# Sums of GIN 2 by a scan on transposed rows, hidden rows kept in SBUF, one bias moved, gathers that skip a row

### What does this kernel compute?

```python
def _gin_conv(x, src, dst, wa, ba, wb, bb):
    agg = jax.ops.segment_sum(x[src], dst, num_segments=N_NODES)
    h = x + agg
    h = jnp.maximum(h @ wa + ba, 0.0)
    return h @ wb + bb
h = _gin_conv(x, src, dst, w1a, b1a, w1b, b1b)      # GIN 1: 128 -> 64 -> 64
h = jnp.maximum(h, 0.0)
h = _gin_conv(h, src, dst, w2a, b2a, w2b, b2b)      # GIN 2: 64 -> 256 -> 256
x = _layernorm(x + h @ wl + bl)                     # w2b @ wl is folded: 256 -> 128
...
x = _layernorm(x + relational_gcn(x))               # gathers x[src]
x = _layernorm(x + gcn(x))                          # gathers x[src]
x = _layernorm(x + three_gat_layers(x))             # each gathers h[src]
```

### Which lines change?

GIN 1 leaves its hidden features transposed in the first 64 partitions of msgs, whose chunks it has read by then, and still stores them to DRAM for the gathers; VectorE also adds the bias row bc to the rows xd and they are stored back. GIN 2 transposes the gathered rows into PSUM and sums them with the scan; it adds the transposed rows from SBUF. The selection matrix, selection matmuls, carries, the load of hs, the copy of the transposed sums and the bias add leave GIN 2. Sources that are no real row now point to 1 << 20 in place of row SLOTS, and all gathers by row_i get a bounds check that skips them; the rings of GIN 2 and of the relational stage are cleared first (1024 and 2048 elements a partition, on GpSimd).

```diff
-        nc.gpsimd.memset(rows[:].rearrange("p a b o -> p (a b o)"), SLOTS).then_inc(blank, 1)
+        nc.gpsimd.memset(rows[:].rearrange("p a b o -> p (a b o)"), SKIP).then_inc(blank, 1)
...
+    def hidden(self, g):
+        t = self.msgs[0:H].rearrange("p (g c) f -> p g (c f)", c=G4)
+        if isinstance(g, int):
+            return t[:, g, 0:GN]
+        return t[:, bass.ds(g, 1), 0:GN].rearrange("p o f -> p (o f)")
... GIN 1, SyncE
+                        wait(sp, s["dve_b"], i - UN + 1)
                         sp.dma_start(xd[:, u], self.slots(self.xd, k, u)).then_inc(arrived[u], 16)
...
+                    if live(k, u, 3, AG):
+                        w = (u - 3) % 2
+                        sp.wait_ge(s["dve_b"], i - 2)
+                        sp.dma_start(self.slots(self.xd, k, u, 3), xb[:, w]).then_inc(outb[w], 16)
... GIN 1, ScalarE
-                        wait(act, s["pe_h"], i - 5)
-                        nc.scalar.activation(ht[:, u % 2], p_b[0:H, :], ACT.Relu, bias=self.b1b[:]).then_inc(s["act_b"], 1)
+                        nc.scalar.activation(self.hidden(i - 4), p_b[0:H, :], ACT.Relu, bias=self.b1b[:]).then_inc(s["act_b"], 1)
... GIN 1, VectorE, after the copy of p_r to et_c and before the copy of p_h to h1
+                    if live(k, u, 2, AG):
+                        dve.wait_ge(arrived[(u - 2) % UN], 16 * (k + (0 if u < 2 else 1)))
+                        self.stored(dve, outb, k, u, 2)
+                        nc.vector.tensor_tensor(xb[:, u % 2], xd[:, (u - 2) % UN], self.each(self.bc[:]), ALU.add).then_inc(s["dve_b"], 1)
... GIN 2, GpSimd
-                self.ring_gather(nc, pool, sb, sem, self.row_i, self.t2, H, ring, garr, s["summed"])
+                nc.gpsimd.memset(ring[:].rearrange("p a b c -> p (a b c)"), 0.0).then_inc(s["blank"], 1)
+                pool.wait_ge(s["blank"], 1)
+                self.ring_gather(nc, pool, sb, sem, self.row_i, self.t2, H, ring, garr, s["pe_t"], 1,
+                                 bounds_check=SLOTS + NPAD - 1, oob_is_err=False)
... GIN 2, TensorE
-                    sums(0)
-                    if live(k, u, 3, AG):
-                        self.hold(pe, (s["dve_r"], i - 2), (s["act_t"], i - 3))
+                    if live(k, u, 1, AG):
+                        v, w = (u - 1) % UN, (u - 1) % 2
+                        self.hold(pe, (garr[v], 16 * G4 * (k + (0 if u < 1 else 1))), (s["dve_s"], i - 2))
                         for j in range(G4):
-                            t = nc.tensor.transpose(p_t[0:H, j * D:(j + 1) * D], r[:, (u - 3) % 2, j, :], self.ident[:])
+                            t = nc.tensor.transpose(p_t[0:H, w, j * D:(j + 1) * D], ring[:, v, j, :], self.ident[:])
                         t.then_inc(s["pe_t"], 1)
-                    sums(1)
                     second(0)
-                    sums(2)
+                    second(1)
                     first(0)
-                    sums(3)
+                    second(2)
                     first(1)
-                    for j in range(1, G4):
-                        second(j)
+                    second(3)
... GIN 2, ScalarE
-                    carry(1)
-                    if live(k, u, 3, AG):
-                        act.wait_ge(s["pe_t"], i - 2)
-                        wait(act, s["pe_c"], 2 * (i - 3))
-                        nc.scalar.activation(rt[:], p_t[0:H, :], ACT.Copy).then_inc(s["act_t"], 1)
-                    carry(2)
+                    rectify(0)
                     norm((0, 1))
-                    carry(3)
-                    rectify(0)
-                    carry(4)
+                    rectify(1)
                     norm((2, 3))
-                    rectify(1)
... GIN 2, VectorE
+                        nc.vector.tensor_tensor_scan(at[:, w], fl[0:H, f], p_t[0:H, w], start, ALU.mult, ALU.add).then_inc(s["dve_s"], 1)
...
-                        nc.vector.tensor_tensor(r[:, w].rearrange("p a b -> p (a b)"), p_s[w][:, 0:G4 * H],
-                                                hs[:, (u - 2) % UN].rearrange("p a b -> p (a b)"), ALU.add).then_inc(s["dve_r"], 1)
-                    if live(k, u, 5, AG):
-                        dve.wait_ge(s["dve_y"], i - 4)
-                        link.put(nc.vector.tensor_tensor(y[:, v], y[:, v], self.each(self.bc[:]), ALU.add))
-                    if live(k, u, 0, AG):
-                        wait(dve, s["summed"], (i - 1) * G4)
-                        self.select_group(m[:, u % 2], k, u, 0).then_inc(s["dve_m"], 1)
+                        nc.vector.tensor_tensor(rt[:, u % 2], self.hidden(i - 2), at[:, u % 2], ALU.add).then_inc(s["dve_r"], 1)
... relational stage, GpSimd
+                nc.gpsimd.memset(ring[:].rearrange("p a b c -> p (a b c)"), 0.0).then_inc(blank, 1)
...
-                        self.gather_group(pool, k, u, AG, self.row_i, stage, staged, self.t3, ring, D, garr, freed)
+                        self.gather_group(pool, k, u, AG, self.row_i, stage, staged, self.t3, ring, D, garr, freed,
+                                          bounds_check=SLOTS + NPAD - 1, oob_is_err=False)
... GAT, stage over the nodes, GpSimd
-                self.resident_gather(self.row_i, self.th[layer], XW, got)
+                self.resident_gather(self.row_i, self.th[layer], XW, got, bounds_check=SLOTS + NPAD - 1, oob_is_err=False)
```

More of the change, by code:

```diff
@@ L39 @@
 BIG = 1e30
+SKIP = 1 << 20
 UN = 4
@@ L398, in _ @@
                 sp.dma_start(self.where.rearrange("(p t) o -> p (t o)", p=128), deg_tmp[:]).then_inc(gone, 16)
+                sp.dma_start(self.msgs[0:1, :, D:XW], self.t4[SLOTS:SLOTS + 8, :].rearrange("a f -> (a f)")[0:4 * CHUNKS]
+                             .rearrange("(o c f) -> o c f", o=1, f=4)).then_inc(gone, 16)
                 for n in range(2):
@@ L403, in _ @@
                 sp.dma_start(self.flags.rearrange("(p k) -> p k", p=ROWP), goes16[:]).then_inc(gone, 16)
-                sp.wait_ge(gone, 64)
+                sp.wait_ge(gone, 80)
                 sp.wait_ge(loaded, 16 * n_loads)
@@ L926, in wait_sums, with ring_gather @@
         dve.wait_ge(carried, min(n + 1, AG - 1) * G4 + (G4 - 1 if n == AG - 1 else 0) if isinstance(n, int) else (n + 1) * G4)
-    def ring_gather(self, nc, pool, sb, sem, idx, table, width, ring, arrived, summed, count=AG):
+    def ring_gather(self, nc, pool, sb, sem, idx, table, width, ring, arrived, freeing, per, count=AG, **bound):
         stage = sb("g_stage", [128, UN, G4], I32)
@@ L934, in freed @@
             def freed(k, u):
-                return ((summed, (UN * k + u - UN + 1) * G4),)
-            self.gather_group(pool, k, u, count, idx, stage, staged, table, ring, width, arrived, freed)
+                return ((freeing, (UN * k + u - UN + 1) * per),)
+            self.gather_group(pool, k, u, count, idx, stage, staged, table, ring, width, arrived, freed, **bound)
         steps(pool, count, 0, step)
@@ L969, in phase_gin1 @@
             xd = sb("xd", [128, UN, G4, D]); fl = sb("fl", [128, UN, GN], BF16)
-            at = sb("at", [D, 2, GN]); rt = sb("rt", [D, 2, GN]); ha = sb("ha", [H, GN]); ht = sb("ht", [H, 2, GN])
+            at = sb("at", [D, 2, GN]); rt = sb("rt", [D, 2, GN]); ha = sb("ha", [H, GN]);
+            xb = sb("xb", [128, 2, G4, D])
             h1 = sb("h1", [128, 2, G4, H])
@@ L980, in phase_gin1 @@
             arrivede = [sem(f"arrivede{u}") for u in range(UN)]
-            out2 = [sem(f"out2_{u}") for u in range(2)]
+            out2 = [sem(f"out2_{u}") for u in range(2)]; outb = [sem(f"outb_{u}") for u in range(2)]
             names = ("pe_t", "pe_x", "pe_e", "pe_r", "pe_a", "pe_b", "pe_h", "act_e", "act_a", "act_b", "dve_s", "dve_r", "dve_e",
                      "dve_h", "fin", "root", "least", "blank", "first_e", "last_e", "mix", "pe_rows", "rows4", "pe_ends",
-                     "runs", "pe_in", "fixed", "pe_cols")
+                     "runs", "pe_in", "fixed", "pe_cols", "dve_b")
             s = {n: sem(n) for n in names}
@@ L1024, in _ @@
                 self.all_stored(sp, out2, AG)
+                self.all_stored(sp, outb, AG)
             @block.tensor
@@ L1072, in step @@
                         for j in range(G4):
-                            t = nc.tensor.transpose(p_h[:, j * H:(j + 1) * H], ht[:, (u - 5) % 2, j * D:(j + 1) * D], self.ident[0:H, 0:H])
+                            t = nc.tensor.transpose(p_h[:, j * H:(j + 1) * H], self.hidden(i - 5)[:, j * D:(j + 1) * D], self.ident[0:H, 0:H])
                         t.then_inc(s["pe_h"], 1)
@@ L1220, in phase_gin2 @@
         with ctx:
-            ring = sb("ring", [128, UN, G4, H]); hs = sb("hs", [128, UN, G4, H]); xd = sb("xd", [128, UN, G4, D])
-            m = sb("m", [128, 2, G4, 128]); r = sb("r", [128, 2, G4, H]); rt = sb("rt", [H, GN])
+            ring = sb("ring", [128, UN, G4, H]); xd = sb("xd", [128, UN, G4, D]); fl = sb("fl", [128, UN, GN], BF16)
+            at = sb("at", [H, 2, GN]); rt = sb("rt", [H, 2, GN])
```

(67 more changed lines are left out.)

### Where does the old version spend its time?

The page is one execution under the profiler, slowest core; times in us unless marked ns, Lnnn a source line. Parts: engine busy times, 40 slices in busy tenths (PEclk is TensorE's granted clock), DMA queues, the critical chain, the costliest instruction groups (busy, mean ns, idle before and its releaser), DMA issues. The chain is left out here.

```text
span 4170.4 us, 87571 instructions
## 1 busy us (share of the span) xinstructions
PE 3329.0 (80%) x20707; PEld 2572.5 (62%) x20707; DVE 2564.5 (61%) x9508; ACT 2475.3 (59%) x6301; POOL 2412.6 (58%) x2826
## 2 busy tenths in 40 slices
PE   4999999970588699888858889367992789987984
PEld 2555555540345366544447789366991789986884
DVE  2888888760433356589958944387444966666442
ACT  1888888760122166656646667267662868875663
POOL 3776555667677277477758757500772037704776
PEclk9999999985797699999979999678995999995555
DMA  2556666850344244445536679455992669953331
GB/s 68 181 186 201 206 208 206 151 117 0 98 128 112 63 116 136 118 128 159 161 119 194 201 253 300 125 167 180 296 294 72 197 206 282 279 190 115 116 124 51
DMA packets 426877, 677.97 MB, mean 163 GB/s; under 512 B 80997, under 2 KB 161406, under 8 KB 426744
## 3 DMA queue, kind: packets, MB, share of 16 engines
q1 hardware_dynamic: 352344, 554.56, 41.9%
q0 software_dynamic: 74400, 121.87, 11.7%
HBM read 384.90 MB, written 295.47 MB: 163 GB/s over the span
## 5 line engine op out<-in xcount | busy, mean ns | idle before, releaser
L535 POOL DMA_INDIRECT msgs<-t_gat,row_i x600 | 578.8, 965 | 685.6 <-POOLq L123 489.4
L527 POOL DMA_INDIRECT de_g_ring<-in_x,de_g_stage_x x200 | 195.2, 976 | 169.9 <-DMA t_xd<-de_g_ring 121.4
L1651 PEld LDWEIGHTS n_p_q<-mean_col,n_sq 128*128 128x128 f32 x2352 | 289.3, 193 | 0.0
L1651 PE MATMUL n_p_q<-mean_col,n_sq 128*128 128x1 f32 x2352 | 281.8, 241 | 0.0
L2272 POOL DMA_INDIRECT out_rows<-a_res,a_stage x200 | 197.2, 986 | 96.6 <-issue 88.9
L1108 ACT ACTIVATE g_tr<-g_p_e 128x512 f32<-128x512 f32 x50 | 29.9, 597 | 373.4 <-PE g_p_e L1057 373.4
L535 POOL DMA_INDIRECT msgs<-in_x,src_i x200 | 212.1, 1060 | 65.1 <-issue 65.1
L572 POOL DMA_INDIRECT t_where<-de_g_stage_id,de_g_stage_own x200 | 197.0, 985 | 89.7 <-issue 50.2
L527 POOL DMA_INDIRECT g_g_rows<-t_where,g_g_stage x200 | 201.2, 1006 | 82.4 <-issue 47.6
L527 POOL DMA_INDIRECT g_ring<-t_h,g_g_stage x200 | 200.0, 1000 | 77.2 <-issue 48.5
L1490 PE MATMUL rg_p_b<-bases,rg_gt 128*128 128x512 f32 x400 | 207.3, 623 | 44.9 <-DVE rg_mg L1596 42.4
(11 more groups left out here) (400 smaller groups left out, 10002.4 us busy)
## 6 DMA issues: line engine op xcount, KB each, us to landing
n_h<-t_gat SPq DMA_DIRECT2D x294, 264.0 KB
t_gat<-n_hn SPq DMA_DIRECT2D x196, 264.0 KB
t_x<-de_x SPq DMA_DIRECT2D x196, 256.0 KB
a_h<-t_gat SPq DMA_DIRECT2D x150, 264.0 KB
t_gat<-a_hn SPq DMA_DIRECT2D x100, 264.0 KB
t_gat<-de_h SPq DMA_DIRECT2D x98, 264.0 KB
g_xd<-t_xd SPq DMA_DIRECT2D x100, 256.0 KB
n_x<-t_x SPq DMA_DIRECT2D x98, 256.0 KB
```

Source lines behind the costliest of these rows:

```text
L527: nc.gpsimd.indirect_dma_start(out=ring[:, u, j, 0:width], out_offset=None, in_=table, in_offset=bass.IndirectOffsetOnAxis(ap=stage[:, u, ...
L535: self.nc.gpsimd.indirect_dma_start(out=self.msgs[:, c, 0:width], out_offset=None, in_=table, in_offset=bass.IndirectOffsetOnAxis(ap=idx[: ...
L1651: last = self.nc.tensor.matmul(p_q[:, j:j + 1], sq[:, j * D:(j + 1) * D], self.mean_col[:], start=True, stop=True)
```

### What were the times without the change?

| what | us |
|---|---|
| median of three runs | 4162.07 |
| profiled execution, device time | 4172.08 |
| its span in the profile | 4170.4 |
| busy: PE, DVE, ACT, POOL | 3329.0, 2564.5, 2475.3, 2412.6 |
| GIN 1, 1100 to 1150: PE, DVE, POOL busy of 50 | 40.37, 19.67, 36.31 (granted clock 1.00) |
| GIN 1, 1350 to 1400: PE, DVE, POOL busy of 50 | 46.80, 17.21, 8.84 (granted clock 0.69) |
| GIN 2, 1600 to 1650: PE, DVE, ACT, POOL busy of 50 | 49.65, 32.99, 33.70, 36.84 (granted clock 1.00) |
| GIN 2's selection matmuls, first to last start | 1441.2 to 1738.8 |
| their busy time from 1500 to 1700 (34 groups) | 54.7 on PE |
| stage of GAT layer 0 over the nodes, 2610 to 2640: PE, POOL of 30 | 30.00, 22.68 |
| the same, 2640 to 2670: PE, POOL of 30 | 3.37, 22.68 |
| the same, 2670 to 2700: PE, POOL of 30 | 2.34, 6.97 |
| GAT layer 1, 3120 to 3150: PE, POOL of 30 | 8.78, 22.69 |

### Did it help?

New time over old: 1.070, so slower.

| | median us | runs |
|---|---|---|
| before | 4162.56 | 10 |
| after | 4449.07 | 10 |

The ratio is 1.070, with a 95% interval of 1.066 to 1.074: 286 us slower, against a forecast of 4167 us. One of the ten executions before took 13109 us; the median of the other nine is 4162.07 us. The profiled execution of after took 4504.39 us, 55 us more than the median.

The account below looks back on a forecast made before the run. The prediction had POOL's gathers bound GIN 2, a PE and VectorE loop GIN 1, and POOL GAT layers 0 and 1. Its terms, -34 + 16 + 21 + 2 = +5 us, gave 4167 us, 8 times in 10 between 4135 and 4195.

Parts of the forecast that it names:

- GIN 2, forecast -34 us: GIN 2: without selection matmuls waiting for carries PE needs less per group and POOL sets the pace; -34 us.
- The step that failed: GIN 2, per group: PE about 4.6 us instead of 5.9, VectorE about 4.8, POOL 5.3 and so the pace.
- the new last gather (1700): GIN 2: fifty groups from 1434.65 put the last gather near 1700, where the last selection matmul stood at 1738.8.
- The clock, not in the sum at all: GIN 2: the sum -34 + 16 + 21 + 2 had no term for a changed clock there.
- The way named for a slower end: GIN 2's VectorE path keeps 5.9 us, GIN 1 pays 0.7 us every group: 4220 us; slower by over 2%: 0.03.
- POOL as GIN 2's limit: GIN 2: POOL issues a group's four gathers every 5.09 us, 5.3 with bounds checks, and sets the pace.
- GIN 1, forecast +16 us: GIN 1's loop: the new bias add costs 0.5 us a group at clock 1.00, for 30 to 35 of 50 groups.
- The GAT layers, forecast +21 us: GAT layers 0 and 1: the barrier waits for POOL's 200 gathers, each 0.053 us longer; 10.6 us, twice.
- The relational stage, forecast +2 us: Relational stage: VectorE's, so its longer gathers fit in; clearing its ring adds 2 us.

### Why was the prediction wrong?

The forecast was no change, 4167 us (4135 to 4195); measured were 4449 us. Main cause of the loss: in GIN 2 VectorE's program has the scan ahead of y, the add that empties the one PSUM bank of the second product and adds the rows xd, and TensorE's next products wait for y. So each group has TensorE idle for 2.2 us, and with these pauses TensorE runs the stage at a granted clock of 0.50 in place of 1.00. With y moved ahead of the scan, and nothing else, the kernel took 4166.9 us.

**GIN 2, forecast -34 us, measured +255.** The step that failed is the one that added up each engine's work per group (TensorE 4.6 us, VectorE 4.8, POOL 5.3) and took the largest for the pace. No engine was short of time; the order between them was what counted. Transposes (0.6 us), scan (1.27), y (0.66) and then the products run one after the other through two engines. At full clock it is 2.9 us from the start of the transposes to that of the products, and about 4.1 us for both products of the group, which makes the 7.0 us a group that were measured with two constant matmuls put into each pause. The kernel before has y as VectorE's first instruction of a step, and TensorE does selection matmuls and transposes while it runs. The forecast counted the removed selection matmuls as a gain only; they also were what TensorE did while it waited for y. The sum had a second flaw: it set the new last gather (1700) against the old last selection matmul (1738.8), where the old last gather had stood at 1720.0.

**The clock, not in the sum at all.** The forecast of GIN 2 took 1.00 for granted, as the rows of before had it. The first pause of 2.04 us came at 1470.7, and from 1473.8 on a pair of the first product's matmuls took 2.07 us instead of 1.12. Two constant matmuls in each pause, more work and no wait removed, brought the clock back to 1.00 and the kernel from 4449 to 4248 us (one run): some 200 of the 286 us are the clock. The length of the chain is another 71 us. Set against these 274 us are 19 us that the change does gain in GIN 2, which takes 305.0 us with y first and took 324.3 before. The Trainium skill, in "TensorE: Matmul & The Clock Gate", under "What's actually happening", says that the throttled state is the default and that activity releases it; the traces agree in both directions, 0.50 with the pauses and 1.00 with them filled.

**The way named for a slower end.** A slower end was foreseen if GIN 2's new path through VectorE (transposes, scan, add, products) set the step. It was the right place, but it was priced as a group that stays at 5.9 us, 4220 us in all. The chain alone makes it 7.0, and the clock 10.9.

**POOL as GIN 2's limit.** The forecast had GpSimd's gathers set the pace, 5.3 us a group. That is wrong with y first too: a group takes 5.5 us, and taking the bounds checks away as well changed the stage by 0.4 us (305.0 to 304.6). What is left there is TensorE's own pass of about 5.0 us (45.4 of 50 us busy) and 0.5 us of waiting for y. TensorE's pass had been put at 4.6 us, 0.4 too low, and VectorE's at 4.8 us, where it is busy for 4.0.

**GIN 1, forecast +16 us, measured +5.** The forecast had the bias add lengthen the loop by 0.5 us a group in the groups at full clock. It is in the loop, but its size was off. With y first, GIN 1 takes 304.7 us from the first to the last scan with the add and 300.0 without it, 0.1 us a group on average. The add of 0.7 us stands in VectorE's program between a small copy out of PSUM (of p_r) and the scan, and it partly fills gaps: in the changed kernel copy and scan start 1.12 us apart (1215.57 to 1216.69), and before they started 0.86 us apart in some groups (1183.57 to 1184.43) and 1.13 in others (1196.07 to 1197.20). With the add VectorE has no gap there; each instruction starts some 0.1 us before the recorded end of the one ahead (1216.36, where the add ran from 1215.72 for 0.72 us). In the two profiled executions of before and after, which both have stretches of GIN 1 at a lower clock, it is 316.7 and 319.5 us.

**The GAT layers, forecast +21 us, held.** A gather with a bounds check takes 0.053 us more, and the node stages of layers 0 and 1 end with POOL. The time from the first gather to the next stage's first transposes went from 266.8 (2425.3 to 2692.1) to 277.6 us (2693.9 to 2971.5) in layer 0 and from 267.5 to 277.3 in layer 1. With the checks removed from the kernel with y first, the whole fell by 17.5 us.

**The relational stage, forecast +2 us.** Clearing its ring took 1.8 us, as forecast. Its longer gathers did not quite fit in: from the first gather to that of the stage behind it took 361.8 us before, 365.7 after, and 361.7 with y first and no checks.

**That y first lands at 4167 us, the number forecast, is luck in part:** from the first to the last matmul on gathered rows GIN 2 gains 25 us and not 34, GIN 1 loses 5 and not 16. The kernels before that ran beside it had a median of 4154.7 us. So with the order mended the change still gains nothing and loses a little, 1.0047 of before (1.0021 to 1.0072), because the bounds checks eat what GIN 2 gives: without them it is 0.9982 (0.9964 to 1.0001).

### What carries over to other kernels?

When a change takes work out of a loop over several engines, write down the new order in each engine's program and follow the longest chain of waits through one step; sums of busy time per engine miss it. Ask of each removed instruction what wait it covered, and put an add that frees a PSUM bank ahead of anything that waits for this step's matmuls (4449 to 4167 us here), or give the product a second bank (4161 us, one run). A short pause of TensorE in every step can cost more than its length: read the granted clock of the stage, and count the work at half clock in the slower case.

### What did the runs show of the hardware?

- Pauses of 2.0 to 2.3 us in every group of 11 us, with TensorE busy for 40 of 50 us in the records, went with a granted clock of 0.50 for over 500 us. GIN 1 of the same kernel had TensorE busy for the same 40 of 50 us from 1200 to 1300, with one pause of 1.2 to 1.4 us in each group of 6.3 us, and a granted clock of 1.00. The kernel before had pauses of up to 1.4 us there too, and a granted clock of 1.00 up to 1250 and 0.69 to 0.85 behind it, which stays unexplained. The busy share of a stretch doesn't tell the clock, since matmuls at half clock are busy for longer (2.07 against 1.12 us for the same pair).
- Matmuls whose result nobody reads, put into the pauses, made the kernel 201 us faster (4449 to 4248 us, one run), at a granted clock of 1.00 in place of 0.50.
- A bounds check costs GpSimd 53 ns per gather of 128 rows (997 against 944 ns), and the few rows that it skips save nothing that shows. Where gathers end the stage, 200 of them made it about 10 us longer.
